# The order in which a graph layer's edge blocks pass through a ring of five buffers

## The chip, the cores and the metric

The kernel runs on one core of a Trainium2 chip. Its engines are TensorE (PE: matrix products; PEld: its weight loads), VectorE (DVE), ScalarE (ACT), GpSimd (POOL) and SyncE (SP, which here only issues transfers); 16 DMA engines move data between HBM and the on-chip buffers. The metric is the device time of one execution in microseconds (us), as the median of several runs.

## The reference

One graph layer on 1250 nodes of 512 features and 20000 edges, then a mixture-of-experts layer. The part that matters here is the sum over edges:

```
x [1250, 512]; src [20000] random; edge_attr [20000, 512]
dst = sorted(int(1250 * uniform ** 2))        # many edges for small node numbers
xn  = layernorm(x)
msg = relu(xn[src] + edge_attr)
agg = segment_sum(msg, dst, 1250)
h   = relu((xn + agg) @ W1 + b1) @ W2 + b2 + xn
x1  = x + batchnorm(h)
out = x1 + moe(layernorm(x1))                 # 8 experts, 2 of them for each row
```

## The kernel before

The nodes stand in 10 tiles of 128 rows. The edges stand in blocks of 512 (`STEP`): 39 full ones and a tail of 32 edges, so `NSTEP` is 40. A ring of five buffers (`RING`) holds a block's edge features (`ea`, 1 MiB) and its gathered node rows (`xg`, 1 MiB); the 40 steps are 8 rounds (`ROUNDS`) of five ring places. In a full block each partition holds four edges (`J`).

For each step:
- SP loads the block's rows of `edge_attr` into `ea` (L266) as soon as TensorE has ended the step five steps earlier (`s_step`, raised by the small product of L1126).
- POOL launches four indirect transfers (L357), which gather 128 rows of the normalised nodes each by the block's source numbers `srcT[:, g, j]`, once ScalarE has copied away the rows five steps earlier (`s_xgp`).
- ScalarE copies the gathered rows to PSUM in two halves (L461, `to_psum`), DVE adds them to `ea` (L710, `add`), and ScalarE applies relu in place (L466). ScalarE's order is: copy of step n + 1, then relu of step n. DVE's order is: the one-hots of step n, then the addition of step n + 2.
- A block touches the node tiles from `lo` to `hi`, which are read at run time from the table `span_v`. For each of these tiles (one "unit"), DVE makes four one-hot matrices from the target numbers (L734, `segment`), TensorE multiplies each with 128 messages into one PSUM bank (L1122), and DVE adds the bank of the unit before to the aggregate (L725, `accumulate`). A block whose targets lie in one tile is one unit, and a block that straddles a tile boundary is two.

SP, DVE, ACT and PE run seven of the rounds (SP: six, between a first and a last one) as a hardware loop over `i` with the five places written out in it, and the last round written out; POOL has all 40 steps written out. The only order is that of each engine's own program and the semaphores. After the last relu ScalarE casts W1 and W2 (L482). DVE's subtraction for W1 (`split_low(0)`, L753) stands between the one-hots of the last full step and those of the tail. SP issues the loads of W1 and W2 (L290) behind that of the tail. When the aggregate is complete TensorE transposes it (L1068) and the two dense layers, the batch norm, the router and the experts follow.

Of the kernel before, what the change touches and what calls it, by code (L numbers as in the profile page):

```python
# [13 lines left out]
P = 128  # L14
# [5 lines left out]
def gnn_moe_program(nc, x, src, dst, edge_attr, W1, b1, W2, b2, gamma, beta,  # L20
# [14 lines left out]
    J = 4  # L35
    STEP = P * J
    NFULL = E // STEP
    TAILP = E - NFULL * STEP
    NSTEP = NFULL + 1
    RING = 5  # L40
    HALVES = 2
    HJ = J // HALVES
    ROUNDS = NSTEP // RING
# [32 lines left out]
    xn_dram = nc.dram_tensor("xn_rows", [N, D], F32, kind="Internal").ap()  # L76
    x2_dram = nc.dram_tensor("x2_rows", [NP, D], F32, kind="Internal").ap()

    with ExitStack() as ctx:
# [32 lines left out]
        xg = at("xg", O_G + 40 * KB, [RING, J, D])  # L112
# [96 lines left out]
        s_xg = [sem(f"s_xg{r}") for r in range(RING)]  # L209
# [35 lines left out]
        def within(n):  # L245
            return n if isinstance(n, int) else nc.s_assert_within(
                n, 0, CHUNK, skip_runtime_bounds_check_because="at most CHUNK chunks")

        def normed(engine, g, b):

            engine.wait_ge(s_xna, g + 1)
            engine.wait_ge(s_xnv, b - (g + 1))


        @block.sync
        def _(sp):
            for g, (a, b) in enumerate(GROUPS):
                if b < NT:
                    sp.dma_start(x_sb[:, a:b, :], xrows(x, a, b)).then_inc(s_xin[g], 16)
                else:  # L260
                    sp.wait_ge(s_padx, 1)
                    sp.dma_start(x_sb[0:LASTN, NT - 1, :], x[(NT - 1) * P:N, :]).then_inc(s_xin[g], 16)
            sp.wait_ge(s_ids, 64)

            def load_edges(g, r):
                sp.dma_start(ea[:, r, :, :],  # L266
                             edge_attr[bass.ds(g * STEP, STEP), :].rearrange("(p j) d -> p j d", j=J)
                             ).then_inc(s_ea[r], 16)

            AHEAD = 2  # L270
            for r in range(RING):
                if r == AHEAD:
                    sp.wait_ge(s_xnd, 16 * len(GROUPS))
                load_edges(r, r)
            with sp.Fori(1, ROUNDS - 1) as i:
                for r in range(RING):
                    g = i * RING + r
                    sp.wait_ge(s_step, g - RING + 1)
                    load_edges(g, r)
            for r in range(RING):  # L280
                g = NSTEP - RING + r
                sp.wait_ge(s_step, g - RING + 1)
                if g < NFULL:
                    load_edges(g, r)
                else:
                    sp.dma_start(ea[0:TAILP, r, 0, :], edge_attr[g * STEP:E, :]).then_inc(s_ea[r], 16)


            for i, w in enumerate((W1, W2)):
                sp.dma_start(raw[:, i, :].rearrange("p (k d) -> p k d", k=KD), w.rearrange("(k p) d -> p k d", p=P)  # L290
                             ).then_inc(s_w12[i], 16)


            def load_gu(e, q):
                for half, w in enumerate((w_gate, w_up)):
                    sp.dma_start(raw[:, q % SRING, :].rearrange("p (k t c) -> p k t c", k=KD, t=2)[:, :, half, :],
                                 w[e, :, q * MPP * P:(q + 1) * MPP * P].rearrange("(k p) c -> p k c", p=P)
                                 ).then_inc(s_raw[q % SRING], 16)

            def load_dn(e, c):  # L300
                r = (GUC + c) % SRING
                kk = KH // DC
                for half in (0, 1):
                    k0 = c * kk + half * kk // 2
                    sp.dma_start(raw[:, r, half * H:(half + 1) * H].rearrange("p (k d) -> p k d", d=D),
                                 w_down[e, k0 * P:(k0 + kk // 2) * P, :].rearrange("(k p) d -> p k d", p=P)
                                 ).then_inc(s_raw[r], 16)

            sp.wait_ge(s_w12l, 2)
            load_gu(0, 1)  # L310
            sp.wait_ge(s_ul, NC * KD)
            load_gu(0, 2)
            sp.wait_ge(s_l1, NC * KD)
            load_gu(0, 0)
            sp.wait_ge(s_x1, NT)
            sp.dma_start(xrows(out, 0, NT - 1), x_sb[:, 0:NT - 1, :]).then_inc(s_sum0, 16)
            sp.dma_start(out[(NT - 1) * P:N, :], x_sb[0:LASTN, NT - 1, :]).then_inc(s_sum0, 16)

            def rest(e):

                sp.wait_ge(s_wl, e * PARTW + 1)
                load_gu(e, 3)
                for c in range(DC):
                    sp.wait_ge(s_wl, e * PARTW + (c + 2))
                    load_dn(e, c)

            rest(0)
            with sp.Fori(1, NX) as e:
                for q in range(SRING):
                    sp.wait_ge(s_wl, e * PARTW - SRING + (q + 1))  # L330
                    load_gu(e, q)
                rest(e)

            sp.wait_ge(s_all, 1)
# [3 lines left out]
        def _(pool):  # L338
# [13 lines left out]

            def gathers(g, parts=P, width=J):
                for j in range(width):
                    pool.indirect_dma_start(xg[0:parts, g % RING, j, :], None, xn_dram[:, :],  # L357
                                            bass.IndirectOffsetOnAxis(ap=srcT[0:parts, g, j:j + 1], axis=0)
                                            ).then_inc(s_xg[g % RING], 16)

            pool.wait_ge(s_idx, 1)
            pool.wait_ge(s_xnd, 16 * len(GROUPS))
            for g in range(NSTEP):
                if g >= RING:
                    pool.wait_ge(s_xgp, (g - RING + 1) * HALVES)
                if g < NFULL:
                    gathers(g)
                else:
                    gathers(g, TAILP, 1)


            pool.wait_ge(s_sloti, 1)
# [241 lines left out]
        def _(dve):  # L614
# [112 lines left out]
            def segment(g, width=J):  # L727

                lo, hi = (dve.value_load(span_v[0:1, k, bass.ds(g, 1)], min_val=0, max_val=NT - 1) for k in (0, 1))  # L729
                with dve.Fori(lo, hi + 1) as k:  # L730
                    u = dve.snap(unit, min_val=1, max_val=NSTEP * NT)
                    for j in range(width):
                        dve.wait_ge(s_seg, u * J - (J - 1) + j)
                        dve.tensor_tensor(onehot[:, j, :], node[:, bass.ds(k * P, P)],  # L734
                                          dstT[:, bass.ds(g, 1), j].broadcast_to([P, P]), ALU.is_equal
                                          ).then_inc(s_hot, J // width)
                    accumulate(u)
                    dve.reg_mov(behind, k)
                    dve.reg_add(unit, unit, 1)
# [4 lines left out]
            dve.wait_ge(s_spanv, 1)  # L744
            with dve.Fori(0, ROUNDS - 1) as i:
                for r in range(RING):
                    segment(i * RING + r)
                    add((r + 2) % RING, i * RING + (r + 2), i + 1 + (r + 2) // RING)
            def split_low(i):

# [5 lines left out]
            for r in range(RING):  # L756
                g = NSTEP - RING + r
                if g == NFULL:
                    split_low(0)
                segment(g, J if g < NFULL else 1)  # L760
                if r + 2 < RING:
                    add(r + 2, g + 2, ROUNDS, J if g + 2 < NFULL else 1)
            accumulate(dve.snap(unit, min_val=1, max_val=NSTEP * NT + 1))
# [301 lines left out]
        def _(pe):  # L1065
# [46 lines left out]
            def segment(g, r, count, width=J):  # L1112
                lo, hi = (pe.value_load(span_v[0:1, k, bass.ds(g, 1)], min_val=0, max_val=NT - 1) for k in (0, 1))
                with pe.Fori(lo, hi + 1) as k:
                    u = pe.snap(unit, min_val=1, max_val=NSTEP * NT)
                    pe.wait_ge(s_msg, count)
                    pe.wait_ge(s_acc, u)
                    acc = ps[:, bass.ds(u % 2, 1), :].rearrange("p a d -> p (a d)")
                    parts = P if width == J else TAILP
                    for j in range(width):  # L1120
                        pe.wait_ge(s_hot, u * J - (J - 1) + j)
                        pe.matmul(acc, onehot[0:parts, j, :], ea[0:parts, r, j, :], start=(j == 0),  # L1122
                                  stop=(j == width - 1)).then_inc(s_seg, J // width)
                    pe.reg_add(unit, unit, 1)

                pe.matmul(ps[:, 2, 0:1], ident[:, :], ident[:, 0:1], start=True, stop=True).then_inc(s_step, 1)  # L1126

            pe.wait_ge(s_spanv, 1)
            with pe.Fori(0, ROUNDS - 1) as i:
                for r in range(RING):  # L1130
                    segment(i * RING + r, r, i * RING + (r + 1))
            for r in range(RING):
                g = NSTEP - RING + r
                segment(g, r, g + 1, J if g < NFULL else 1)

            def turn_aggregate(a, b):
                for c in range(a, b):
# [207 lines left out]
```

## Time and profile before

| | |
|---|---|
| runs | 782.81, 785.6 and 786.1 us, median 785.6 |
| profiled execution | 783.8 us, its span 781.8 us |
| granted TensorE clock over the span | 0.952 |
| busy | PE 89%, PEld 69%, DVE 60%, ACT 46%, POOL 32% |
| edge stage | products from 44.2 us to 253.7 us |
| DMA over 60 to 240 us | 393 GB/s |

The page cuts the span into 40 slices of 19.5 us and gives each engine's busy share in tenths. The edge stage is slices 2 to 12; what follows is the dense layers and the experts. The chain of waits is followed back from the last instruction, so it says what set the end, while a busy share does not.

### The profile page before, as it was taken

The page shows a single profiled execution, that of the slowest core. Times are in us where ns is not written, and L with a number is a line of the kernel's source. Part 1 is how long each engine was busy: PE and PEld are TensorE (multiplying, and loading weights), DVE is VectorE, ACT ScalarE, POOL GpSimd, SP SyncE. Part 2 cuts the span into 40 slices and gives each one's busy share as a digit, 9 for nine tenths or more (in the row PEclk, how much of TensorE's full clock was granted, in tenths as well). Part 3 has the DMA queues.
Part 4 walks back from the last instruction along what each step waited for, and adds up shares of the span by engine and source line. Part 5 has one row for each costly group of instructions (what it writes and reads, how often), then busy time and mean ns, then how long its engine had stood idle before and what let it go on. Part 6 is the DMA issues. An engine that isn't in the chain of part 4 may idle for free.

```text
span 781.8 us, 11866 instructions
## 1 busy us (share of the span) xinstructions
PE 694.7 (89%) x3331; PEld 540.5 (69%) x3332; DVE 469.0 (60%) x801; ACT 358.8 (46%) x406; POOL 253.3 (32%) x242
## 2 busy tenths in 40 slices
PE   0567797999999899994997999999999999999994
PEld 0433343444444788692895998989989899898993
DVE  7467787887877444868756555545555455554420
ACT  2467676876775431552424452524425254252310
POOL 1577777777730000001400503315032150321301
PEclk9879899999999899985998999999999999999998
DMA  8989999999992013073736643736437364372100
GB/s 295 362 272 394 405 398 409 369 407 402 401 380 81 0 54 108 1 258 93 241 109 230 217 145 113 262 122 223 137 120 255 131 220 136 126 247 80 43 1 34
DMA packets 72591, 161.79 MB, mean 207 GB/s; under 512 B 6361, under 2 KB 39145, under 8 KB 67576
## 3 DMA queue, kind: packets, MB, share of 16 engines
q1 hardware_dynamic: 51808, 98.52, 35.3%
q0 software_dynamic: 17888, 57.63, 20.3%
q10 hardware_dynamic: 2872, 5.37, 2.0%
q8 instruction: 11, 0.18, 0.1%
q14 instruction: 12, 0.10, 0.0%
HBM read 148.63 MB, written 13.51 MB: 207 GB/s over the span
## 4 chain that ended last, share of the span: by engine, by line
PE 66%; POOL 13%; issue 6%; DVE 6%; DMA 4%; ACT 2%; DVEq 1%; ACTq 0%; POOLq 0%
PE ps L1074 19%; PE ps L1078 19%; PE ps L1076 18%; POOL xg L357 13%; PE ps L1122 6%; DMA xg<-xn_rows,srcT 3%; PE ps L1068 3%; DVE stats L642 1%; PE ps L1217 1%; DMA x_sb<-in_x_dram 1%; DVE gu_l L864 1%; DMA xn_rows<-xn 1%; DVEq L729 0%; DVE onehot L734 0%; PE ps L1249 0%
## 5 line engine op out<-in xcount | busy, mean ns | idle before, releaser
L1122 PE MATMUL ps<-ea,onehot 128*128 128x512 f32 (+1 forms) x386 | 184.8, 628 | 33.4 <-DVE onehot L734 33.1
L357 POOL DMA_INDIRECT xg<-xn_rows,srcT x157 | 150.2, 957 | 69.2 <-issue 46.6
L1074 PE MATMUL ps<-rT_h,gu_h 128*128 128x352 f32 x512 | 165.2, 323 | 1.6 <-DVE rT_l L949 1.6
L1078 PE MATMUL ps<-rT_h,gu_l 128*128 128x352 f32 x512 | 165.4, 323 | 0.0
L1076 PE MATMUL ps<-rT_l,gu_h 128*128 128x352 f32 x512 | 164.6, 321 | 0.0
L1122 PEld LDWEIGHTS ps<-ea,onehot 128*128 128x128 f32 (+1 forms) x386 | 73.4, 199 | 114.6 <-issue 102.9
L398 POOL DMA_INDIRECT out_dram<-y_sb,target x24 | 23.8, 990 | 290.4 <-DVE y_sb L966 283.4
L710 DVE TENSOR_TENSOR ea<-ea,ps 128x1024 f32<-128x1024 f32 (+1 forms) x79 | 92.2, 1207 | 24.1 <-ACT ps L461 24.1
L461 ACT COPY ps<-xg 128x1024 f32<-128x1024 f32 (+1 forms) x79 | 77.6, 1006 | 61.5 <-DMA xg<-xn_rows,srcT 38.0
L1074 PEld LDWEIGHTS ps<-rT_h,gu_h 128*128 128x128 f32 x512 | 96.1, 188 | 2.6 <-DVE rT_l L949 2.1
L1078 PEld LDWEIGHTS ps<-rT_h,gu_l 128*128 128x128 f32 x512 | 97.0, 189 | 0.0
L1076 PEld LDWEIGHTS ps<-rT_l,gu_h 128*128 128x128 f32 x512 | 96.2, 188 | 0.3
L864 DVE TENSOR_TENSOR gu_l<-raw,gu_h 128x2048 fp32r<-128x2048 f32 x32 | 73.5, 2302 | 36.2 <-ACT gu_h L508 33.8
L382 POOL DMA_INDIRECT rows<-x_rows,slot_i x24 | 40.9, 1704 | 151.7 <-DVE slot_i L940 143.7
L563 ACT CAST hT_h<-act_m 128x352 fp32r<-128x352 f32 x64 | 31.1, 487 | 117.3 <-DVE act_m L955 117.3
L1074 PE MATMUL ps<-dn_h,hT_h 128*128 128x512 f32 (+1 forms) x192 | 77.5, 404 | 0.0
L466 ACT ACTIVATE ea<-ea 128x2048 f32<-128x2048 f32 (+1 forms) x40 | 75.0, 1874 | 4.3 <-DVE ea L710 4.3
L1078 PE MATMUL ps<-dn_h,hT_l 128*128 128x512 f32 (+1 forms) x192 | 76.4, 398 | 0.0
L1076 PE MATMUL ps<-dn_l,hT_h 128*128 128x512 f32 (+1 forms) x192 | 76.1, 396 | 0.0
L508 ACT CAST gu_h<-raw 128x2048 fp32r<-128x2048 f32 x32 | 60.7, 1908 | 21.5 <-DMA raw<-in_L_ffn_w_up_dram 13.9
L508 ACT CAST dn_h<-raw 128x2048 fp32r<-128x2048 f32 x16 | 29.8, 1908 | 78.0 <-PE ps L1078 75.1
L734 DVE TENSOR_TENSOR onehot<-node,dstT 128x128 f32 (+1 forms) x193 | 47.4, 288 | 27.8 <-PE ps L1122 22.4
(189 smaller groups left out, 828.6 us busy)
## 6 DMA issues: line engine op xcount, KB each, us to landing
ea<-in_edge_attr_dram SPq DMA_DIRECT2D x39, 1024.0 KB, 8.0
raw<-in_L_ffn_w_gate_dram SPq DMA_DIRECT2D x32, 512.0 KB, 4.2
raw<-in_L_ffn_w_up_dram SPq DMA_DIRECT2D x32, 512.0 KB, 5.4
raw<-in_L_ffn_w_down_dram SPq DMA_DIRECT2D x32, 512.0 KB, 4.3
xg<-xn_rows,srcT POOLq DMA_INDIRECT x157, 7.8
x_sb<-in_x_dram SPq DMA_DIRECT2D x3, 768.0 KB, 6.2
xn_rows<-xn ACTq DMA_DIRECT2D x3, 768.0 KB
out_dram<-x_sb SPq DMA_DIRECT2D x1, 2304.0 KB
```

The source lines that it names most:

```text
L357: pool.indirect_dma_start(xg[0:parts, g % RING, j, :], None, xn_dram[:, :], bass.IndirectOffsetOnAxis(ap=srcT[0:parts, g, j:j + 1], axis=0 ...
L382: pool.indirect_dma_start(rows[0:w, i, :], None, x2_dram[:, :], column(slot_i, n, i)).then_inc(s_rows[i], 16)
L461: act.copy(ps[:, 4 + h * HJ:4 + h * HJ + n, :], xg[:, r, h * HJ:h * HJ + n, :]).then_inc(s_xgp, HALVES if width < J else 1)
L466: act.activation(ea[:, r, 0:width, :], ea[:, r, 0:width, :], ACT.Relu).then_inc(s_msg, 1)
L508: act.copy((gu_h + dn_h)[q][:, :], raw[:, q % SRING, :]).then_inc(s_wh, 1)
L710: dve.tensor_tensor(ea[:, r, h * HJ:h * HJ + n, :], ea[:, r, h * HJ:h * HJ + n, :], ps[:, 4 + h * HJ:4 + h * HJ + n, :], ALU.add).then_inc ...
L734: dve.tensor_tensor(onehot[:, j, :], node[:, bass.ds(k * P, P)], dstT[:, bass.ds(g, 1), j].broadcast_to([P, P]), ALU.is_equal).then_inc(s_ ...
L864: dve.tensor_tensor((gu_l + dn_l)[q][:, :], raw[:, q % SRING, :], (gu_h + dn_h)[q][:, :].bitcast(F32), ALU.subtract).then_inc(s_wl, 1)
L1074: pe.matmul(o, lh, rh, start=first, stop=False, skip_group_check=True)
L1076: pe.matmul(o, lh, rl, start=False, stop=False, skip_group_check=True)
L1078: ins = pe.matmul(o, ll, rh, start=False, stop=last, skip_group_check=True)
L1122: pe.matmul(acc, onehot[0:parts, j, :], ea[0:parts, r, j, :], start=(j == 0), stop=(j == width - 1)).then_inc(s_seg, J // width)
```

## The change

The steps run through the blocks in another order. Before, step `i * RING + r` (round i, ring place r) works on block `i * RING + r`. After, it works on block `step(i, r) = i + r * ROUNDS`, so each ring place has its own run of eight consecutive blocks: place 0 blocks 0 to 7, place 1 blocks 8 to 15, and so on to place 4 with blocks 32 to 39. The order of blocks is 0, 8, 16, 24, 32, 1, 9, 17, 25, 33, ..., 7, 15, 23, 31, 39. The tail block stays the last. The block's number goes into the address of the edge load, the column of source numbers and of target numbers, and the entry of `span_v`. The counts that the engines wait for, the ring places and the number of instructions stay as they are. The written-out last round uses `step(ROUNDS - 1, r)`.

```diff
+        def step(i, r):
+            return i + r * ROUNDS
 ...
             with sp.Fori(1, ROUNDS - 1) as i:
                 for r in range(RING):
-                    g = i * RING + r
-                    sp.wait_ge(s_step, g - RING + 1)
-                    load_edges(g, r)
+                    sp.wait_ge(s_step, i * RING - RING + (r + 1))
+                    load_edges(step(i, r), r)
 ...
-            for g in range(NSTEP):
-                if g >= RING:
-                    pool.wait_ge(s_xgp, (g - RING + 1) * HALVES)
-                if g < NFULL:
-                    gathers(g)
-                else:
-                    gathers(g, TAILP, 1)
+            for i in range(ROUNDS):
+                for r in range(RING):
+                    g = step(i, r)
+                    if i:
+                        pool.wait_ge(s_xgp, ((i - 1) * RING + r + 1) * HALVES)
+                    if g < NFULL:
+                        gathers(g, r)
+                    else:
+                        gathers(g, r, TAILP, 1)
 ...
             with dve.Fori(0, ROUNDS - 1) as i:
                 for r in range(RING):
-                    segment(i * RING + r)
+                    segment(step(i, r))
                     add((r + 2) % RING, i * RING + (r + 2), i + 1 + (r + 2) // RING)
 ...
-                segment(g, J if g < NFULL else 1)
+                segment(step(ROUNDS - 1, r), J if g < NFULL else 1)
 ...
             with pe.Fori(0, ROUNDS - 1) as i:
                 for r in range(RING):
-                    segment(i * RING + r, r, i * RING + (r + 1))
+                    segment(step(i, r), r, i * RING + (r + 1))
```

The instructions of every engine stand in the same order in both kernels; only line numbers differ. Two places show it. On TensorE, the start of the loop over rounds, its first ring place, before (the two TENSOR_LOADs read a block's `lo` and `hi`, and the branch of L1114 closes the loop over its units):

```order
L1113 TENSOR_LOAD span_v
L1113 ISA x3
L1113 TENSOR_LOAD span_v
L1113 ISA x2
L1114 UNCONDITIONAL_BRANCH
L1115 ISA
L1121 ISA [waits s_acc,s_msg]
L1122 ISA [waits s_hot]
L1122 MATMUL ps<-ea,onehot 128x512
```

And the same place after:

```order
L1118 TENSOR_LOAD span_v
L1118 ISA x3
L1118 TENSOR_LOAD span_v
L1118 ISA x2
L1119 UNCONDITIONAL_BRANCH
L1120 ISA
L1126 ISA [waits s_acc,s_msg]
L1127 ISA [waits s_hot]
L1127 MATMUL ps<-ea,onehot 128x512
```

Nothing moved; the loads of `span_v` read another entry, so the loop over units may run once where it ran twice. On SP, the body of the loop over rounds, before:

```order
L266 ISA [waits s_step]
L266 DMA ea<-in_edge_attr_dram 128x2048
L278 REGISTER_ALU
L266 ISA [waits s_step]
L266 DMA ea<-in_edge_attr_dram 128x2048
```

And after:

```order
L270 ISA [waits s_step]
L270 DMA ea<-in_edge_attr_dram 128x2048
L281 REGISTER_ALU
L270 ISA [waits s_step]
L270 DMA ea<-in_edge_attr_dram 128x2048
```

Again nothing moved; the transfers' addresses in `edge_attr` are 8 MiB apart from one ring place to the next instead of 1 MiB.

## Rows read from the trace of the kernel before

**Rows 1.** Page, part 2: busy share of the DMA engines, 40 slices, tenths

```profile
DMA  8989999999992013073736643736437364372100
```

**Rows 2.** Chain of waits, 60 to 200 us: by line; start us, us, what

```profile
by line: POOL xg L357 53.9%; issue 19.8%; DMA xg<-xn_rows,srcT 16.6%; PE ps L1122 5.1%; ACT ps L461 1.5%; DVEq L729 1.4%; DVE ea L710 0.6%; DVE onehot L734 0.6%; DVEq L734 0.2%; DVEq L730 0.2%; DVEq L725 0.1%; ACTq L470 0.1%; DVE agg L725 0
...
170.38 13.99 DMA xg<-xn_rows,srcT
...
192.68 7.13 PE ps L1122 x16
```

**Rows 3.** Timeline of PE, from 188 us: start, length, line, tiles, count, idle before

```profile
188.76 3.70 PE L1122 MATMUL ps<-ea,onehot 128*128 128x512 f32 x8 [1.40 <-DVE onehot L734]
...
192.66 7.13 PE L1122 MATMUL ps<-ea,onehot 128*128 128x512 f32 x16
...
219.22 7.13 PE L1122 MATMUL ps<-ea,onehot 128*128 128x512 f32 x16 [0.15 <-DVE onehot L734]
...
226.85 3.69 PE L1122 MATMUL ps<-ea,onehot 128*128 128x512 f32 x8 [0.39 <-DVE onehot L734]
...
230.52 7.13 PE L1122 MATMUL ps<-ea,onehot 128*128 128x512 f32 x16
...
238.04 3.70 PE L1122 MATMUL ps<-ea,onehot 128*128 128x512 f32 x8 [0.27 <-DVE onehot L734]
...
241.71 7.12 PE L1122 MATMUL ps<-ea,onehot 128*128 128x512 f32 x16
...
248.81 3.68 PE L1122 MATMUL ps<-ea,onehot 128*128 128x512 f32 x8
...
252.61 1.11 PE L1122 MATMUL ps<-ea,onehot 32*128 32x512 f32 x2
```

**Rows 4.** Page, part 5: the one-hot matrices, busy, mean ns, idle before

```profile
L734 DVE TENSOR_TENSOR onehot<-node,dstT 128x128 f32 (+1 forms) x193 | 47.4, 288 | 27.8 <-PE ps L1122 22.4
```

**Rows 5.** Gathers (all), their landing (all; from 216.8 us), edge loads' landing

```profile
L357 POOL DMA_INDIRECT xg<-xn_rows,srcT x157: 878/949/1510, 25.1 to 222.0; - x157
DMA to landing us min/median/max: 3.6/7.8/14.0
...
DMA to landing us min/median/max: 10.0/10.7/12.1
...
DMA to landing us min/median/max: 4.7/8.0/9.1
```

**Rows 6.** Timeline of PE, 84 to 146 us, places 8, 9, 13 and 17

```profile
86.21 3.69 PE L1122 MATMUL ps<-ea,onehot 128*128 128x512 f32 x8 [1.23 <-DVE onehot L734]
...
93.31 6.48 PE L1122 MATMUL ps<-ea,onehot 128*128 128x512 f32 x8 [3.29 <-DVE onehot L734]
...
115.20 3.69 PE L1122 MATMUL ps<-ea,onehot 128*128 128x512 f32 x8 [0.39 <-DVE onehot L734]
...
134.39 9.86 PE L1122 MATMUL ps<-ea,onehot 128*128 128x512 f32 x16 [3.85 <-DVE onehot L734]
```

**Rows 7.** Windows: stretch, busy time (count) of each engine, granted clock, DMA

```profile
90.00:105.00 15.00, 11.53 (x24) 5.32 (x24) 12.02 (x22) 12.23 (x12) 11.34 (x13) 0.77 1.02 401
```

**Rows 8.** Timeline of ACT: copy of place 28, relu of place 27

```profile
184.48 1.96 ACT L461 COPY ps<-xg 128x1024 f32<-128x1024 f32 x2 [2.40 <-DMA xg<-xn_rows,srcT]
186.38 1.91 ACT L466 ACTIVATE ea<-ea 128x2048 f32<-128x2048 f32 x1
```

**Rows 9.** Timeline, 246 to 255 us, ACT and DVE: casts of W1 and W2, subtraction

```profile
247.73 3.68 ACT L482 CAST W_h<-raw 128x2048 fp32r<-128x2048 f32 x2
...
249.93 2.28 DVE L753 TENSOR_TENSOR W_l<-raw,W_h 128x2048 fp32r<-128x2048 f32 x1
```

**Rows 10.** DMA queues, 60 to 240 us: packets, MB, share of 16 engines

```profile
DMA packets 16374, 70.66 MB, mean 393 GB/s; under 512 B 2712, under 2 KB 2712, under 8 KB 12265
...
q0 software_dynamic: 10658, 34.87, 50.5%
q1 hardware_dynamic: 5714, 35.78, 49.9%
```

More of the change, by code:

```diff
@@ L273, in _ @@
                     sp.wait_ge(s_xnd, 16 * len(GROUPS))
-                load_edges(r, r)
+                load_edges(step(0, r), r)
             with sp.Fori(1, ROUNDS - 1) as i:
                 for r in range(RING):
-                    g = i * RING + r
-                    sp.wait_ge(s_step, g - RING + 1)
-                    load_edges(g, r)
+                    sp.wait_ge(s_step, i * RING - RING + (r + 1))
+                    load_edges(step(i, r), r)
             for r in range(RING):
-                g = NSTEP - RING + r
-                sp.wait_ge(s_step, g - RING + 1)
+                g = step(ROUNDS - 1, r)
+                sp.wait_ge(s_step, NSTEP - 2 * RING + (r + 1))
                 if g < NFULL:
@@ L351, in _, with gathers @@
             pool.iota(em8_i[:, :], pattern=[[1, NX]], base=-NX, channel_multiplier=0).then_inc(s_const, 1)
-            def gathers(g, parts=P, width=J):
+            def gathers(g, r, parts=P, width=J):
                 for j in range(width):
-                    pool.indirect_dma_start(xg[0:parts, g % RING, j, :], None, xn_dram[:, :],
+                    pool.indirect_dma_start(xg[0:parts, r, j, :], None, xn_dram[:, :],
                                             bass.IndirectOffsetOnAxis(ap=srcT[0:parts, g, j:j + 1], axis=0)
-                                            ).then_inc(s_xg[g % RING], 16)
+                                            ).then_inc(s_xg[r], 16)
             pool.wait_ge(s_idx, 1)
             pool.wait_ge(s_xnd, 16 * len(GROUPS))
-            for g in range(NSTEP):
-                if g >= RING:
-                    pool.wait_ge(s_xgp, (g - RING + 1) * HALVES)
-                if g < NFULL:
-                    gathers(g)
-                else:
-                    gathers(g, TAILP, 1)
+            for i in range(ROUNDS):
[7 more added lines that the diff above has]
+                        gathers(g, r, TAILP, 1)
             pool.wait_ge(s_sloti, 1)
@@ L1130, in _ @@
                 for r in range(RING):
-                    segment(i * RING + r, r, i * RING + (r + 1))
+                    segment(step(i, r), r, i * RING + (r + 1))
             for r in range(RING):
                 g = NSTEP - RING + r
-                segment(g, r, g + 1, J if g < NFULL else 1)
+                segment(step(ROUNDS - 1, r), r, g + 1, J if g < NFULL else 1)
             def turn_aggregate(a, b):
```

## Prediction

> I call the 40 turns of the edge loop places 0 to 39 (round times five plus ring place), and the 512-edge blocks that they work on blocks. Before, place p works on block p. A unit is one pass over one node tile: four products, which stand as eight MATMUL rows in the trace.
>
> **What bounds the kernel now.** I read the page's slices first: the 16 DMA engines are full for the first 12 slices, to about 234 us, and then mostly idle [rows 1]. So the edge stage is the part with its own limit. Then the chain of waits, to see whether that limit is on the path. From 60 to 200 us it runs over GpSimd's launches of the gathers (53.9%) and their transfers (16.6%), up to a transfer that starts at 170.38 and takes 13.99 us, landing at 184.37; ScalarE copies it, and from 192.68 the chain is on TensorE [rows 2]. So there are two regimes. Until about 185 us the gathers feed the stage and TensorE waits for them. After that TensorE is the path. In its own rows, counted back from the tail place (252.61, two rows), 248.81 is place 38, 241.71 is place 37 and 192.66 is place 28; from there no idle gap is over 0.4 us [rows 3].
>
> What makes the late part slow stands in the row counts: an ordinary place is x8 and takes 3.69 us, places 28, 33, 35 and 37 are x16 and take 7.13, and place 30's row is of the same kind [rows 3]. The reference explains it: targets are the square of a uniform number, sorted, so late node tiles have few edges and late blocks straddle two tiles more often. From the inputs, blocks 12, 17, 21, 25, 28, 30, 33, 35 and 37 straddle; every other block lies in one tile. That makes 40 + 9 = 49 units, as the 193 one-hot rows say (48 x 4 + 1) [rows 4].
>
> The gathers are launched without stop, 157 of them from 25.1 to 222.0 us, about 5.05 us per place; those of place 38 land 10.0 to 12.1 us after launch [rows 5]. From start to start a place costs TensorE about 3.8 us with one unit (3.67 and 3.80) and 7.4 with two (7.63, 7.52, 7.10) [rows 3], against 5.05 of supply: one-unit places catch up, straddling ones fall behind. Before, five of the last twelve fall behind.
>
> **The change, part by part.** It adds and removes no instruction, wait, byte or unit: each queue issues the same rows. Only the block read at a place differs, which is 8r + i in round i, ring place r. The nine straddling blocks move to places 7, 8, 9 (blocks 17, 25, 33), 19 (35), 21 (12), 23 (28), 27 (21), 29 (37) and 33 (30).
>
> *Early cluster, places 7 to 9.* Before, place 8 starts at 86.21, and place 9 at 93.31 after 3.29 us idle, and takes 6.48 us instead of 3.69 [rows 6]: the clock granted over 90 to 105 us is 0.77, so part of it ran at 1.2 instead of 2.4 GHz [rows 7]. Place 7 starts one supply interval before place 8, at 81.2. Now three double places run from there: 7.4 each, to about 103.5, then 107.3, 111.1, 114.9 for places 10 to 12. Before, place 12 itself is double, and place 13 starts at 115.20 [rows 6]. So by place 13 the cluster has cost nothing; its work filled idle time and replaced block 12. On the way the loads of places 12 to 14 wait for the ends of 7 to 9 and go out up to 6 us later; loads land 8.0 us after issue in the median [rows 5], and the block of place 14 is needed only about 112. I charge nothing, but keep 2 us of lost DMA time (half of the traffic for up to 4 us) for the range.
>
> *Middle.* Where the gathers feed the stage, TensorE's backlog is overwritten by each late landing, so doubles there cost only if they stand just before place 28. Doubles at 19, 21, 23 against 17, 21, 25: nothing.
>
> *Late part.* Before, place 27 starts at 188.76, 4.4 us after the gather of place 28 landed [rows 2, 3]. (ScalarE copies the next place's rows ahead of this place's relu: 1.96 + 1.91 us, then the product [rows 8].) That start stays. From there to the end the places 27 to 38 hold 15 units now. A unit in the unbroken stretch costs (252.61 - 192.66) / 16 = 3.75 us [rows 3], so the tail place would start at 188.76 + 15 x 3.75 = 245.0 instead of 252.61. A second way: place 33 is double in both orders, and as many doubles stand between 27 and 33 as before, so place 33 ends alike; behind it two doubles are gone, 2 x (7.4 - 3.8) = 7.2 us, so 245.4. The loads of W1 and W2 and the last edge loads therefore go out at their old times.
>
> *What is late next.* (a) The gathers: place 38's land by 220.8 + 12.1 = 232.9 [rows 5]; 4.4 us later place 37 may start, 237.3, then two places of 3.8 us: 244.9. This meets the first sum within half a microsecond, so TensorE has the gathers on its heels and a faster TensorE alone would give no more. (b) VectorE's subtraction for W1, 2.28 us, stands ahead of the last one-hot and waits for ScalarE's cast of 1.84 us, behind the tail's relu. Before it ends at 252.21, 0.4 ahead of the tail product [rows 9]. Now ScalarE's relus of 38 and 39 end near 241.1, the cast 243.0, the subtraction 245.3, the tail starts 245.7. I take 245.6: 7.0 us gained of 252.61.
>
> All that follows waits for the aggregate, so it moves by the same 7.0 us and its length stays. Sum: 783.8 - 7.0 = 776.8 for the profiled execution (span 781.8). The runs' median is 785.6, 1.8 higher; against it, 778.6.
>
> *The edge loads' addresses.* Within a load nothing changes: a contiguous MiB. But successive loads are 8 MiB apart instead of 1. The engines are busy all of 60 to 240 us, the edge queue with 49.9% of 16 engines, gathers with 50.5% [rows 10], so there is no room for slower packets. No row shows this distance; from below it is worth nothing, from above I price it as a rival. The Trainium skill has a rule against it: "DMA: Bandwidth & Descriptors", section Latency and other measured facts, says that copies whose per-partition row pitch in HBM is a large power of two fall from 207 GB/s at 512 KiB to 103 at 8 MiB, and calls channel aliasing of lock-stepped streams an inference. By that figure, if it held between whole loads, edge packets would take twice as long and the stage some 90 us more, an estimate from that page; before, loads 1 MiB apart move at 393 GB/s together with the gathers [rows 10], so I give it little.
>
> **The rivals.**
> *A, supply late at the end (gain 2 to 5).* Gathers of places 36 to 38 land 2 to 4 us later, since the cluster starved the queues or earlier edge loads compete. For it: landings take up to 14 us. Against: edge loads at places 32 to 38 go out at their old times, and the dip that the slow place 17 of before caused (9.86 us instead of 7.13, [rows 6]) goes. Time 778.6 + 3.5 = 782.
> *B, the clock.* A drop costs 2.8 us at a single place (6.48 against 3.69), seen after idle stretches of 3.29 and 3.85 us [rows 6]. With fewer doubles TensorE waits more, and drops could come at places 34 to 38. Against: before 27 they are absorbed, and behind it the computed gaps are under 1 us. Two of them: 778.6 + 5.6 = 784, no change.
> *C, more gain.* The gathers land after 8 us (the overall median is 7.8, [rows 5]) instead of 12, and place 27 starts with place 26's end at about 186.5: 245.6 - 2.3, so 776.
> *D, slower: the addresses.* Edge packets slow down. Each per cent costs half a per cent of the 200 us of full engines, 1.0 us, all of it on the path through the gathers. From 7% it eats the gain, from 11% the kernel is slower by over 0.5%; at 20% it is 778.6 + 20 = 799.
>
> **How the numbers follow.** A measurement of this kernel can tell about 0.5%, 3.9 us, from no change. Forecast 0.58 (gain 5 to 9); A 0.17; B 0.08; C 0.10; D 0.07. Faster by over 0.5% (below 781.7) are the forecast, C and a third of A: 0.74. Within it the rest of A, B, and a little of D: 0.19. Slower: 0.07. I predict 778.5; the likeliest case has 776 to 781. The range, 775 to 783.5, takes in C and A and leaves B's worst and D out.
>
> **What would show it.** In the trace after, TensorE's x16 rows stand at places 7, 8, 9, 19, 21, 23, 27, 29 and 33 and none behind; place 13 starts near 115; place 33 ends near 226.5; the tail place starts near 245.6 with little idle before it; the launches still end at 222.9. From the aggregate to the end the length is unchanged. The forecast is wrong if landings near the end grow past 12 us, if the launches wait for ScalarE, if edge loads take clearly over 8.0 us (D), or if a place behind 33 runs at the lower clock (B).

## The result

The changed kernel takes 778.12 us (median of 5 runs, 776.08 to 779.48) against 783.13 us (median of 5, the three shown above and two more): ratio 0.9931, 95% interval 0.9907 to 0.9956. In a second series the medians were 779.91 us (12 runs) and 783.18 us (35 runs): ratio 0.9955, interval 0.9935 to 0.9976. So it is faster, by 3.3 to 5.0 us. The forecast was 778.5 us, from a gain of 7.0. The time fits, but partly by luck: the gain was too large by 2 us or more, and the base of 785.6, a median of three runs, was 2.4 us above what more runs give.

The profiled execution took 778.88 us, its span 776.8, 5.0 less than before. Of the page after, part 2, the slices of TensorE, of the granted clock and of the DMA engines; the last is to be set beside [rows 1]:

```profile
PE   0565998799999999985997999999999999999994
...
PEclk9978999999999899976998999999999999999998
DMA  8989999999993013082637734737347373472100
```

The DMA engines are again full for twelve slices. What changed is who is on the path. The chain of waits of after, 120 to 160 us and, for its first line, 60 to 256 us:

```profile
by line: PE ps L1127 43.6%; POOL xg L360 25.2%; issue 11.7%; DMA xg<-xn_rows,srcT 8.2%; DVE onehot L739 2.8%; DVEq L734 1.8%; PE ps L1073 1.4%; PE ps L1079 0.6%; DVE ea L715 0.6%; PE ps L1131 0.5%; ACT ps L466 0.5%; DVE agg L730 0.5%; DVEq 
...
125.09 16.12 DMA xg<-xn_rows,srcT
...
141.32 1.02 ACT ps L466
```

The last gather on the path is one that starts at 125.09 and takes 16.12 us; before it was one that started at 170.38 [rows 2]. TensorE's products are the path from 145.6 us on instead of 192.7. Its timeline after, to set beside [rows 3] (start, length, line, tiles, count, idle before):

```profile
69.81 5.56 PE L1127 MATMUL ps<-ea,onehot 128*128 128x512 f32 x8 [7.59 <-DVE onehot L739]
...
191.21 7.13 PE L1127 MATMUL ps<-ea,onehot 128*128 128x512 f32 x16
...
202.51 7.12 PE L1127 MATMUL ps<-ea,onehot 128*128 128x512 f32 x16
...
221.46 7.13 PE L1127 MATMUL ps<-ea,onehot 128*128 128x512 f32 x16
...
229.10 3.70 PE L1127 MATMUL ps<-ea,onehot 128*128 128x512 f32 x8 [0.39 <-DVE onehot L739]
...
232.77 3.69 PE L1127 MATMUL ps<-ea,onehot 128*128 128x512 f32 x8
...
247.77 1.12 PE L1127 MATMUL ps<-ea,onehot 32*128 32x512 f32 x2
```

The first line is place 4, which started late and ran in part at the lower clock (5.56 us instead of 3.69); it matters below. Places 27, 29 and 33 are double and none behind, as forecast. From the start of place 33 to the tail it is 247.77 - 221.46 = 26.31 us against 252.61 - 219.22 = 33.39: 7.08 saved. But place 27 starts at 191.21 instead of 188.76 and place 33 at 221.46 instead of 219.22, 2.24 later. 7.08 - 2.24 = 4.84 is the gain at the end of the stage. Behind it nothing changed: 776.8 - 247.8 = 529.0 us after the tail's start, and 781.8 - 252.6 = 529.2 before.

So the question for the experiments: where do the 2.2 us go that are lost before place 33? Four answers: the addresses (edge loads 8 MiB apart); the cluster of three straddling blocks at places 7 to 9, which holds back edge loads and so the DMA engines (theory E); the three at 19, 21 and 23 (theory M); or the late place 4 at the lower clock.

### The profile page after: what moved, and what is told of

The parts are those of the page before. It is cut to its first block, busy times and chain, and to the rows that moved or that the text cites. A ratio compares the mean times of both kernels' runs of the same rounds, so it can differ in the third digit from the quotient of the medians.

```text
span 776.8 us, 11872 instructions
## 1 busy us (share of the span) xinstructions
PE 690.7 (89%) x3331; PEld 538.6 (69%) x3332; DVE 467.7 (60%) x801; ACT 358.3 (46%) x406; POOL 254.9 (33%) x242
## 4 chain that ended last, share of the span: by engine, by line
PE 71%; POOL 10%; DVE 6%; issue 5%; DMA 4%; ACT 2%; DVEq 1%; ACTq 0%; POOLq 0%
PE ps L1079 19%; PE ps L1083 19%; PE ps L1081 18%; PE ps L1127 11%; POOL xg L360 10%; PE ps L1073 3%; DMA xg<-xn_rows,srcT 2%; DVE stats L647 1%; PE ps L1222 1%; DVE onehot L739 1%; DMA x_sb<-in_x_dram 1%; DVE gu_l L869 1%; DMA xn_rows<-xn 1%; DVEq L734 0%; PE ps L1254 0%
## 5 line engine op out<-in xcount | busy, mean ns | idle before, releaser
L1127 PE MATMUL ps<-ea,onehot 128*128 128x512 f32 (+1 forms) x386 | 181.9, 619 | 32.0 <-DVE onehot L739 31.5
L971 DVE SCALAR_TENSOR_TENSOR y_sb<-ps,w_slot,old 128x512 f32<-128x512 f32 (+1 forms) x24 | 18.0, 749 | 73.1 <-PE ps L1083 73.1
```

## The experiments

In the kernels e1 to e7 some sums of the aggregate are wrong or missing, so the router sees other numbers and the experts' table gets one chunk more. The groups of instructions of e1_addr show it: 576 rows of this product instead of the 512 on the page before.

```profile
L1077 PE MATMUL ps<-rT_h,gu_h 128*128 128x352 f32 x576 | 185.8, 323 | 1.4 <-DVE rT_l L952 1.4
```

The total time of e1 to e7 (824.7 to 833.6 us) therefore says nothing beside 783, and I read only their edge stage: the start of the tail product, from one profiled execution each. The expectations name totals as well, and nothing can be read from those. How much that start varies can be judged from executions with the same places of straddling blocks: 252.61, 252.28 and 252.03 at the old places, but also 255.31 (e1), and 247.77 and 247.95 for the changed kernel. So one execution can lie 3 us off, and a single difference of 2 or 3 us is weak evidence by itself.

**The addresses alone.**

```diff
-                    load_edges(g, r)
+                    load_edges(step(i, r), r)      # kernel before; the rest of it unchanged
```

> The kernel before, with only the edge loads reading from the addresses of the new order (8 MiB apart); units, gathers and one-hots stay in the old order, so messages pair the wrong edge rows. If only the places of the straddling blocks matter: the time of before, 783 us (within 2), tail product starting at 252.6, edge loads landing in a median of 8.0 us. If the new addresses slow the loads (the rival for the 2 us that are missing from the forecast gain): 785 to 787, loads landing in over 8.3 us.

Total 833.57 us, one chunk more. The tail product started at 255.31, 2.7 later than before. This alone would have spoken for the addresses, but products at the lower clock stand in other places in this execution, one of them late: place 25 took 8.83 us where 7.13 is the rule. So it was repeated with the data dependence taken out: the dense layers read `x_sb` instead of `agg`, in a baseline and in the variant.

```diff
-                        last = turn(TURNED[c % 4], k * P, agg[:, c, k * P:(k + 1) * P])
+                        last = turn(TURNED[c % 4], k * P, x_sb[:, c, k * P:(k + 1) * P])
```

> The kernel before with the dense layers reading x instead of the aggregate, so that no change to the edge stage's numbers can change the experts' row counts. Baseline for the next one. Its time may be one chunk of the experts (about 47 us) more or less than 783; its edge stage is that of before, tail product near 252.6.

> The same, and only the edge loads at the new order's addresses, 8 MiB apart. No effect of addresses: within 1.5 us of f1_before_noagg. If the addresses are worth the 2 us by which the forecast gain was too large: slower by 1.5 to 3.

The baseline took 785.05 us and the variant 783.47 (medians of 12 runs each), tail products at 252.28 and 252.03. The new addresses are not slower; if anything 1.6 us faster, with no reason that I can show. The rival D falls: loads of a contiguous MiB 8 MiB apart move as fast as loads 1 MiB apart, and edge loads landed in a median of 8.1 us in both f1 and f2 (8.0 before, 8.0 and 8.2 in the two profiles of after). The rule of the Trainium skill that was weighed beside it ("DMA: Bandwidth & Descriptors", section Latency and other measured facts) is about the pitch between the rows of one transfer, which no run here changed; carried over to the distance between whole transfers it does not hold here.

**The number of units alone.**

```diff
-                    segment(i * RING + r)
+                    segment(i * RING + r, step(i, r))   # lo and hi of the second, data of the first
```

> The kernel before, with only the number of units taken from the new order: TensorE and VectorE read lo and hi of block i + 8r, while loads, gathers and target numbers stay in the old order (so some one-hots are of the wrong node tile). If the places of the straddling blocks make the whole effect: as after, 778 us (776 to 780), tail product near 247.8. If addresses or gathers have a part in the gain: nearer to 783.

The tail product started at 247.11 (total 829.78). With the old addresses and the old gathers, and only the straddling at the new places, the stage ends as in the changed kernel (247.77). So gain and loss both come, within what one execution can show, from where the second units stand. The late place 4 is not needed for the loss either: here place 7 started at 80.77 as forecast, not at 84.33 as in the changed kernel, and the tail product came only 0.7 earlier.

**The price of the late units.**

```diff
-                segment(g, J if g < NFULL else 1)
+                segment(g, J if g < NFULL else 1, (0, 0))   # last round: hi = lo
```

> The kernel before, with the second unit left out of the five blocks of the last round (places 35 and 37, so their second node tile is not summed). By the price of the prediction, 3.6 us a unit, the tail product starts 7.2 us earlier, 245.4, and the time is 776. Rival: the gathers of place 38 land near 233 and hold it, with less than 7: 778 or more.

The tail product started at 246.52 (total 825.41), 6.1 earlier than before. TensorE's timeline of e3:

```profile
220.20 7.13 PE L1122 MATMUL ps<-ea,onehot 128*128 128x512 f32 x16 [0.16 <-DVE onehot L734]
...
246.52 1.12 PE L1122 MATMUL ps<-ea,onehot 32*128 32x512 f32 x2
```

From place 33 to the tail 26.32 us, 7.07 less than before: the price of 3.6 us for a late unit is right (7.2 forecast), and it is paid in full as long as TensorE is the path. The rest of the difference is place 33's start, 1.0 later in this execution.

**The floor.**

> The kernel before with no second unit anywhere (40 units; each block is summed into its first node tile alone). What is left is the floor of the gathers. The launches end at 222.9, place 38 lands near 232, and the tail product starts near 244.5 to 245.5: 775 to 776 us. If TensorE or ScalarE and not the gathers set it, the tail starts earlier, below 243.

> The kernel after with no second unit anywhere (each block summed into its first node tile alone). If the order acts only by where the straddling blocks stand, it equals the kernel before with no second unit, within 1.5 us (775 to 776). If addresses matter, it is slower than that by 2 or more.

With 40 units (`lo` read in place of `hi` everywhere) the tail product started at 244.10 in the old order and 245.72 in the new (totals 827.66 and 828.67). Nine units less, at 3.6 us each 32 us of TensorE, bring the old order only 8.5 us. This is ScalarE's timeline of e4, the copy of place 38's rows:

```profile
232.51 1.96 ACT L461 COPY ps<-xg 128x1024 f32<-128x1024 f32 x2 [2.91 <-DMA xg<-xn_rows,srcT]
```

ScalarE waits for the gather at the very end: here the gathers are the limit, and place 38's has landed just before 232.51, as forecast (232.9). The floor for the tail product is 244 to 246. Products at the lower clock stand at other places in the two, which may be part of the 1.6 us between them; one execution each does not settle it.

**Which straddling blocks cost the missing 2 us.** In both, the changed kernel with some second units left out:

```diff
+            for a, b, tls in ((0, 2, (0, 0)), (2, 7, (0, 1))):   # e6: rounds 0 and 1 single
+            for a, b, tls in ((0, 3, (0, 1)), (3, 5, (0, 0)), (5, 7, (0, 1))):   # e7: rounds 3 and 4
```

> The kernel after with the second units of places 7, 8 and 9 left out. Theory E (the early cluster starves the DMA queues: edge loads go out up to 8 us late, DMA moves 378 GB/s instead of 399 over 60 to 90 us, later gathers land late and TensorE is on the path from place 18): the missing gain comes back, place 18 starts near 142 instead of 145.6, the tail near 245.5, 776 us. Theory M (the three doubles at 19, 21 and 23 make the backlog by themselves): no change from after, 778.

> The kernel after with the second units of places 19, 21 and 23 left out (rounds 3 and 4). Theory M: place 27 starts when its gathers allow, near 188.8 instead of 191.2, and the tail near 245.4, 775.7 us. Theory E as well, if the backlog of the cluster is carried by these doubles; if the gathers are late throughout, place 27 still starts at 190.5 or later and the time stays near 778.

Without places 7 to 9's second units (e6) the tail product started at 244.59, 3.2 us earlier than after. Without those of 19, 21 and 23 (e7) it started at 247.96: no gain, though TensorE has 11 us less to do. The totals (824.69 and 830.88, four runs each) point the same way, though their wrong sums differ. Theory M falls. Place 27 started at 189.96 in e7, 1.25 earlier than after, but that was lost again on the gathers, as shown below. Windows of 60 to 90 and 90 to 130 us (busy time of PE, PEld, DVE, ACT and POOL, granted clock, DMA share, GB/s), first before:

```profile
60.00:90.00 30.00, 24.54 (x60) 11.50 (x60) 21.78 (x41) 20.58 (x18) 22.68 (x25) 0.94 1.01 399
90.00:130.00 40.00, 35.88 (x87) 16.78 (x87) 32.63 (x61) 29.32 (x24) 30.48 (x32) 0.91 1.02 402
```

after:

```profile
60.00:90.00 30.00, 21.11 (x50) 9.73 (x49) 18.11 (x34) 18.69 (x15) 22.69 (x25) 0.89 0.99 378
90.00:130.00 40.00, 38.61 (x102) 18.29 (x100) 35.31 (x68) 30.44 (x24) 30.43 (x32) 1.00 0.99 386
```

e6_early_single:

```profile
60.00:90.00 30.00, 25.87 (x60) 11.83 (x60) 20.79 (x38) 19.37 (x16) 22.69 (x25) 0.89 1.01 396
90.00:130.00 40.00, 31.23 (x68) 14.56 (x69) 29.17 (x51) 29.10 (x24) 30.26 (x33) 0.83 1.02 402
```

e7_mid_single:

```profile
60.00:90.00 30.00, 23.47 (x55) 10.78 (x53) 19.79 (x37) 19.92 (x17) 22.70 (x25) 0.89 0.99 383
90.00:130.00 40.00, 37.12 (x96) 17.50 (x96) 31.39 (x64) 26.29 (x21) 30.25 (x33) 1.00 0.99 384
```

The last number is what the reader is to see, in the window of 90 to 130 us. Where the cluster stands, the DMA engines move 384 to 386 GB/s, where it is gone 402, as before. Over all profiles of this case it is 381 to 390 with the cluster (after twice, e2, e7, g1) and 402 to 404 without (before, f1, f2, e3 to e6, e8), except for e1's 392. The gap lies where the cluster's loads are missing. SP issued the loads of places 12, 13 and 14 at 91.76, 99.39 and 107.03 in the changed kernel, each just after one of the double places 7 to 9 had ended, and at 84.66, 89.14 and 100.22 in e6. Windows of 76 to 84 and 100 to 116 us, first after:

```profile
76.00:84.00 8.00, 7.21 (x18) 3.44 (x19) 7.69 (x15) 8.00 (x7) 6.10 (x7) 1.00 0.96 326
100.00:116.00 16.00, 15.50 (x41) 7.32 (x40) 13.74 (x29) 12.13 (x11) 12.28 (x13) 1.00 0.97 359
```

e6_early_single:

```profile
76.00:84.00 8.00, 7.83 (x22) 3.77 (x21) 7.81 (x15) 6.43 (x6) 6.17 (x7) 1.00 0.98 377
100.00:116.00 16.00, 14.33 (x38) 6.89 (x38) 15.12 (x29) 15.66 (x13) 12.18 (x13) 1.00 1.02 401
```

16 GB/s less over 40 us is 0.64 MB, 1.6 us of transfer. It is hard to make up, since the engines are full from there on. The loss in 60 to 90 us (378 against 399 GB/s) is another matter: it lies at 76 to 84 us, before place 7 has started (84.33), and comes from the late place 4, whose end frees the load of place 9 (issued at 75.67, 13 us after the one before it). It is not tied to the new order: e3_last_single, in the old order, had place 4 at 70.60 and moved 366 GB/s in that window. So the cluster accounts for 1.6 of the 3.2 us by this count; what the other 1.6 are is not shown. The lower clock is not the cause of the loss: e6 had a granted clock of 0.83 in 90 to 130 us, against 1.00 with the cluster, and ended earlier.

The late gathers come out at the far end. ScalarE's timeline of e7:

```profile
236.38 1.96 ACT L466 COPY ps<-xg 128x1024 f32<-128x1024 f32 x2 [2.01 <-DMA xg<-xn_rows,srcT]
```

And of e6:

```profile
232.87 1.96 ACT L466 COPY ps<-xg 128x1024 f32<-128x1024 f32 x2 [0.99 <-DMA xg<-xn_rows,srcT]
```

In both ScalarE waits for place 38's gather. With the cluster it lands 3.5 us later than without it; without it, it lands as the forecast said (232.9). So leaving out later units brings nothing.

**The cluster added to the kernel before.** An empty second unit at places 7, 8 and 9 of the old order; its one-hots match no edge, so the result is complete and total times can be compared:

```diff
-                with pe.Fori(lo, hi + 1) as k:
+                with pe.Fori(lo, hi + (1 + more)) as k:    # more = 1 in round 1, ring places 2 to 4
```

> The kernel before, full result, with an empty second unit (the one-hots of the next node tile, which match nothing) at places 7, 8 and 9, so that it has the early cluster of the new order beside its own straddling blocks. Theory E (the cluster holds back edge loads, the DMA engines lose 1 to 1.5 MB by 130 us, later gathers land late): slower by 2 to 4 us, 785 to 787. If idle time absorbs it, as forecast: no change, within 1 of the kernel before.

(For this the loop over rounds is split in three.) 785.59 us (12 runs) against 783.18: ratio 1.0036, interval 1.0020 to 1.0053, 2.4 us slower. The tail product started at 254.95, 2.3 later than before. Place 13 in TensorE's timeline, place 25 in the chain of waits, and the window of g1:

```profile
120.22 3.70 PE L1123 MATMUL ps<-ea,onehot 128*128 128x512 f32 x8 [0.39 <-DVE onehot L734]
```

```profile
178.03 8.82 PE ps L1123 x16
```

```profile
90.00:130.00 40.00, 38.77 (x99) 18.13 (x100) 33.61 (x69) 28.74 (x23) 30.43 (x32) 1.00 1.00 387
```

The window has 387 GB/s again. In this kernel place 12 straddles as well, so place 13 starts at 120.22 instead of 115.20 [rows 6] and TensorE's own backlog may have a share. In the profiled execution so has the clock: place 25 took 8.82 us instead of 7.13, 1.7 of the 2.3 us. The same stood in e1 (8.83), which has no added units and whose tail product was as late. So the twelve runs of g1 show that three early units cost 2.4 us in all; its profile does not show by which of these ways.

**The changed kernel again.**

> The changed kernel once more, for a second profile: does TensorE again stay on the path from place 18 on (tail product 247 to 248), or was that this one execution? Time 778, within 1.5. Theory E says again; if the low clock at place 4 of the first profile was the cause, the tail product may come at 245.5.

779.91 us (12 runs). The second profile repeats the first in its tail product, at 247.95. Place 38's rows were copied from 235.19 in the first, without a wait for the gather; here ScalarE's timeline shows:

```profile
236.37 1.96 ACT L466 COPY ps<-xg 128x1024 f32<-128x1024 f32 x2 [1.03 <-DMA xg<-xn_rows,srcT]
```

Here ScalarE waits for that gather, 3.5 us later than forecast, while TensorE's backlog ends at about the same time. Place 4 ran in part at the lower clock in both executions, but it did so in e6 too (5.39 us), which ended at 244.59. And its late start, 69.8 in both, is not needed: in e7 it started at 66.96, and the tail product came at 247.96 all the same.

**An order without the cluster and without late straddling.** Blocks 38 down to 0, then 39; SP's loop written out:

```diff
-            return i + r * ROUNDS
+            if isinstance(i, int) and i == ROUNDS - 1 and r == RING - 1:
+                return NFULL
+            return (NFULL - 1 - r) - i * RING
```

> Blocks 38 down to 0, then the tail block 39: neighbouring addresses as before, and the straddling blocks at places 1, 3, 5, 8, 10, 13, 17, 21 and 26, none behind (SP's loads written out, the rest as in after). Full work and result. If late straddling blocks are what costs: the floor of the gathers, tail product near 245.5, 776 us, better than after by 2. If early straddling blocks starve the queues (theory E), it loses again: 778 to 781.

777.47 us (5 runs, 775.16 to 779.31), against 782.96 before: ratio 0.9919, interval 0.9887 to 0.9952. The tail product starts at 245.50, 2.3 earlier than after, on the floor. The windows, the timeline and the chain of e8:

```profile
60.00:90.00 30.00, 27.73 (x73) 13.06 (x72) 24.62 (x51) 20.98 (x18) 22.69 (x25) 1.00 1.00 384
90.00:130.00 40.00, 38.71 (x100) 18.18 (x99) 33.77 (x68) 28.61 (x24) 30.36 (x32) 1.00 1.02 403
```

```profile
238.02 3.70 PE L1129 MATMUL ps<-ea,onehot 128*128 128x512 f32 x8 [1.47 <-DVE onehot L741]
...
245.50 1.12 PE L1129 MATMUL ps<-ea,onehot 32*128 32x512 f32 x2
```

```profile
by line: POOL xg L362 57.9%; issue 19.1%; DMA xg<-xn_rows,srcT 11.4%; PE ps L1129 4.3%; ACT ps L468 1.5%; DVE hT_l L779 1.3%; PE ps L1075 0.8%; DVE ea L717 0.7%; PE ps L1081 0.7%; PE ps L1083 0.6%; PE ps L1085 0.6%; DVE agg L732 0.4%; ACT h
```

Over 60 to 256 us TensorE's edge products are 4.3% of the chain, where they are 43.6% after: the gathers lead to the end, and TensorE is even idle for 1.47 us before place 37. Its straddling blocks stand early too (1, 3, 5, 8, 10, 13), but with single ones between them, and the DMA engines keep 403 GB/s in 90 to 130 us. In 60 to 90 us they move 384, no more than in the changed kernel, so this order may pay something early too, and yet it ends on the floor. The time lies between the two expectations, 776 and 778 to 781. Its median is the lowest of all, but 0.65 us below the changed kernel's first series and 2.4 below its second is not enough to call it faster than that one.

## Why the prediction was right or wrong

- *What bounds the kernel, and the two regimes*: right. Late straddling blocks were what set the end of the stage before.
- *Early cluster, "I charge nothing"*: this step failed. The sum for TensorE alone was right: from the start of place 7 to that of place 13 it was 34.3 us, against 33.7 summed. Place 13 started at 118.59 and not near 115, because place 7 started at 84.33 and not at 81.2, behind the late place 4. But I followed only TensorE. The loads of places 12 to 14 went out late, and I took the DMA time lost for something that need not be paid, while the same text said that the engines are full all of 60 to 240 us. Three early units cost 2.4 us where added (g1, 12 runs) and 3.2 where removed (e6, one execution), of which I had kept 2 for the range and 0 for the forecast. By bytes the DMA time lost is 1.6 us of this.
- *Middle, "nothing"*: wrong as it stood. I let each late landing overwrite TensorE's backlog until about 185 us. Instead, behind a gather that took 16.12 us, TensorE was on the path from 145.6 and carried its backlog to place 27, which started 2.45 us late. Without the straddling blocks there place 27 started 1.25 earlier, but the stage ended no earlier (e7), so they are not the cause by themselves.
- *Late part, two doubles gone, 7.2 us*: right in size, 7.08 (after) and 7.07 (e3). That place 33 would start alike was wrong by 2.24.
- *What is late next*: (a) the gathers of place 38 were to land at 232.9; in the second profile they landed near 236.3, in the first by 235.19. (b) VectorE's subtraction did not delay the tail; the 0.4 us that I took off for it were not due.
- *Everything behind the stage moves with it*: right, 529.0 against 529.2 us.
- *The rivals*: A is the nearest to what happened, in its mechanism (the cluster holds the queues back) and in its size (gain 2 to 5); it had 0.17. The late gather on the path was an earlier one than it said, though, launched at 125.09 and not for places 36 to 38. D fell (f1, f2). B did not show: no edge product behind place 17 ran at the lower clock in either profile of after.

## What to carry to other kernels

When work is spread evenly, look at what each piece holds back, not only at when its own engine catches up: a buffer ring frees a load at the end of a step, so a run of long steps takes transfer time out of a stage whose DMA engines have none to spare, and here much of it was paid at the end. Put the long steps early but one by one between short ones, and leave the last places to short ones. And read from the chain of waits which resource leads at the end of the stage: once the gathers do so, TensorE's order can bring little more. Compare the GB/s only in windows that the changed steps can have touched, since an early stall can differ as much between two executions of one kernel.

## What the hardware showed that was not expected

Contiguous loads of 1 MiB whose starts lie 8 MiB apart ran as fast as neighbouring ones (783.47 against 785.05 us for the whole kernel, 8.1 us to land in both). The launches of gathers went on at 5.05 us a place in every variant and ended within a microsecond or so of 222.9; what differs is their landing: a median of 10.9 us for those launched from 216 us on before, and 13.1 and 14.1 in the two profiles of after.
